# Local attention in a fused transformer block: the result by tokens, normalised once per tile, and layernorm rows split between two engines

## The diff under test

- The values product now has the transposed probabilities as weights and the values as moving side, so its result has tokens on the partitions and 8 x 64 features along the bank.
- Step N is gone: the exponential's sums of all eight heads are kept in `ng`, and `ov` takes one reciprocal of eight columns and multiplies the whole tile, into the first half of `hn`, as bf16. A new step `oq` transposes it back by four products into `pt`, and ScalarE copies that into `oT`. `wo` comes one slot later; for the last tile of a group `oq` and `wo` stand at the head of `a_part`.
- Layernorm rows: of the eight chunks transposed in `l2`, VectorE evicts four and ScalarE four, from two banks of the slot, with a semaphore `hT_act` that the next user of the slot waits for (`turn_a`).
- The norm products `kn` alternate between the banks `pv` and `pt`; all were in `pv`.

```diff
--- before.py
+++ after.py
@@ -142,9 +142,9 @@
         self.count[kind] = s.n + 1
         holds = {"x": ("t" if s.i % 2 == 0 else "v",) if s.i < NWT else (), "f_tr": ("t",), "f_k": ("a",),
                  "f_v": ("a",), "f_r": ("a",), "f_a": ("a",), "f_b": ("a",), "os": ("a",), "ot": ("t",),
-                 "ox2": ("b0", "b1"), "oy": ("v",), "kq": ("a",), "kn": ("v",),
+                 "ox2": ("b0", "b1"), "oy": ("v",), "kq": ("a",), "kn": ("v",) if s.n % 2 == 0 else ("t",),
                  "kr": ("t", "v") if s.n == QK0[s.g] else ("v",), "vp": ("a",), "S": ("a",),
-                 "T": ("t",), "A": ("v",) if s.h == 0 else (), "wo": ("a",), "l2": ("a",), "w1": ("b0", "b1"),
+                 "T": ("t",), "A": ("v",) if s.h == 0 else (), "oq": ("t",), "wo": ("a",), "l2": ("a",), "w1": ("b0", "b1"),
                  "w2": ("b0",) if s.h == 0 else ("b1",), "xt": ("a",), "wx": ("a",)}.get(kind, ())
         if kind == "A" and s.h > 0:
             s.v = self.turn["v"] - 1
@@ -244,7 +244,8 @@
     if f < 2 * NG:
         beats = kv_beats(f + 1) if f + 1 < 2 * NG else []
         at = GT[f][-1]
-        tail = [[("wm", dict(i=at))] + ([("xl", dict(i=at + 1))] if at + 1 < NT else []), [("l1", dict(i=at))], [],
+        tail = [[("oq", dict(i=at))], [("wo", dict(i=at))],
+                [("wm", dict(i=at))] + ([("xl", dict(i=at + 1))] if at + 1 < NT else []), [("l1", dict(i=at))],
                 [("ln", dict(i=at))], [("l2", dict(i=at, g=f))]]
         for step in tail:
             out += step + (beats.pop(0) if beats else [])
@@ -318,8 +319,6 @@
             out.append(("w1c", dict(l=1, i=q)) if q < 8 else ("w2c", dict(l=1, i=q - 8)))
         if 0 <= k - 3 < len(units):
             out.append(("C", dict(i=units[k - 3][0], h=units[k - 3][1])))
-        if 0 <= k - 2 < len(units):
-            out.append(("N", dict(i=units[k - 2][0], h=units[k - 2][1])))
         if k < len(units):
             out.append(("S", dict(i=units[k][0], h=units[k][1])))
         ffn(half)
@@ -337,15 +336,14 @@
             at, h = units[k - 3]
             if h == HEADS - 1:
                 out.append(("ov", dict(i=at)))
-                if at == GT[nxt][-1]:
-                    out.append(("wo", dict(i=at)))
-                else:
-                    first[k + 1] = [("wo", dict(i=at)), ("wm", dict(i=at))]
+                if at != GT[nxt][-1]:
+                    first[k + 1] = [("oq", dict(i=at))]
+                    first[k + 2] = [("wo", dict(i=at)), ("wm", dict(i=at))]
                     if at + 1 < NT:
-                        later.setdefault(k + 1, []).append(("xl", dict(i=at + 1)))
-                    later.setdefault(k + 1, []).append(("l1", dict(i=at)))
-                    later.setdefault(k + 2, []).append(("ln", dict(i=at)))
-                    later.setdefault(k + 3, []).append(("l2", dict(i=at, g=nxt)))
+                        later.setdefault(k + 2, []).append(("xl", dict(i=at + 1)))
+                    later.setdefault(k + 2, []).append(("l1", dict(i=at)))
+                    later.setdefault(k + 3, []).append(("ln", dict(i=at)))
+                    later.setdefault(k + 4, []).append(("l2", dict(i=at, g=nxt)))
                     if f >= 0 and at == GT[nxt][0]:
                         later.setdefault(k + 1, []).append(("rl", dict(i=hi - 1)))
         out += later.get(k, [])
@@ -618,7 +616,7 @@
         lgb = [sbt(f"lgbb{l}", [128, 16], F32) for l in range(2)]
         b1 = [sbt(f"b1b{l}", [128, 44], F32) for l in range(2)]
         sta = sbt("sta", [128, 16], F32)
-        bst = sbt("bst", [128, 24], F32)
+        bst = sbt("bst", [128, 12], F32)
         phc = sbt("phc", [128, 1], F32)
         wqkv = sbt("wqkvb", [128, 12288], BF16)
         wo = sbt("wob", [128, 4096], BF16)
@@ -671,10 +669,11 @@
         pr = [prs[:, 640 * i:640 * i + 640] for i in range(3)]
         na, nb = (prs.bitcast(F32)[0:48, GW * i:GW * i + GW] for i in range(2))
         pT = [sbt(f"pT{i}", [128, 640], BF16) for i in range(2)]
-        ng = sbt("ng", [128, 12], F32)
+        ng = sbt("ng", [128, 28], F32)
         oT = sbt("oT", [128, 4 * OTW], BF16)
         xin = [sbt(f"xin{i}", [128, DIM], F32) for i in range(2)]
         hn = sbt("hn", [128, DIM], BF16)
+        on = hn[:, 0:512]
         hT = sbt("hT", [128, 8 * 388], BF16)
         ms = sbt("ms", [128, NJ * 388], BF16)
         gl = [sbt(f"gl{i}", [128, 388], BF16) for i in range(2)]
@@ -731,13 +730,21 @@
             "o_stat", "o_ln", "o_rstd", "o_apply", "o_edge", "o_cast"))
         s_ph = sem("phase")
         s_kd, s_kx = sem("k_rotated"), sem("k_roots")
-        s_mx, s_nrm, s_av = sem("s_max"), sem("s_norm"), sem("av_done")
+        s_mx, s_av, s_hTa = sem("s_max"), sem("av_done"), sem("hT_act")
         s_lst, s_lln, s_lrs, s_lap = (sem(nm) for nm in ("h_stat", "h_ln", "h_rstd", "h_apply"))
         s_rad0, s_rad, s_xc = sem("rs_b2"), sem("rs_add"), sem("x1_cast")
 
         def slot_a(a):
 
             return pa[a % 2], a // 2
+
+        half_act = {s.a: s.n for s in STEPS if s.kind == "l2"}
+
+        def turn_a(t, s):
+
+            t.wait_ge(free_a[s.a % 2], s.a // 2)
+            if s.a - 2 in half_act:
+                t.wait_ge(s_hTa, half_act[s.a - 2] + 1)
 
         N_C0, N_C1 = 2, 17
 
@@ -1109,7 +1116,7 @@
                     if n == QK0[s.g]:
                         t.wait_ge(s_xT, 32 * (s.g + 1))
                         t.wait_ge(s_wq, 16 * (G.l + 1))
-                    t.wait_ge(free_a[s.a % 2], a)
+                    turn_a(t, s)
                     for c in range(8):
                         mm = t.matmul(ps[:, 0:w], wqkv[:, 1536 * c + f0:1536 * c + f0 + 128],
                                       xTb[:, GW * c + off:GW * c + off + w], start=(c == 0), stop=(c == 7))
@@ -1132,13 +1139,18 @@
                     off, w = (0, G.wd) if s.h else (G.wd - G.qn, G.qn)
                     j = 4 * (1 - s.h) + i
                     t.wait_ge(s_kx, 5 * s.g + 5)
-                    t.wait_ge(free_v, s.v)
-                    t.matmul(pv[:, 0:w], spread[:, 128 * j:128 * j + 128], rhl[:, off:off + w], start=True,
-                             stop=True).then_inc(full_v, 1)
+                    if n % 2 == 0:
+                        t.wait_ge(free_v, s.v)
+                        t.matmul(pv[:, 0:w], spread[:, 128 * j:128 * j + 128], rhl[:, off:off + w], start=True,
+                                 stop=True).then_inc(full_v, 1)
+                    else:
+                        t.wait_ge(free_t, s.t)
+                        t.matmul(ptf[:, 0:w], spread[:, 128 * j:128 * j + 128], rhl[:, off:off + w], start=True,
+                                 stop=True).then_inc(full_t, 1)
                 elif k == "vp":
                     t.wait_ge(s_xT, 32 * (s.g + 1))
                     t.wait_ge(s_wq, 16 * (KVG[s.g].l + 1))
-                    t.wait_ge(free_a[s.a % 2], a)
+                    turn_a(t, s)
                     for c in range(8):
                         mm = t.matmul(ps[:, 0:512], xTb[:, GW * c + 128 * i:GW * c + 128 * i + 128],
                                       wqkv[:, 1536 * c + 1024:1536 * c + 1536], start=(c == 0), stop=(c == 7))
@@ -1147,8 +1159,8 @@
                     X, h = TILES[i], s.h
                     ro = 64 * (h % 2)
                     if h == 0:
-                        t.wait_ge(free_v, BY["kn", QK0[KV0[X.l] + X.g + 1] - 1].v + 1)
-                    t.wait_ge(free_a[s.a % 2], a)
+                        t.wait_ge(free_t, BY["kn", QK0[KV0[X.l] + X.g + 1] - 1].t + 1)
+                    turn_a(t, s)
                     q0 = 388 * (h // 2) + (X.qc if X.m == 128 else 0)
                     for p, kc, w in key_pieces(X):
                         kc += RING * (h // 2)
@@ -1160,7 +1172,8 @@
                     mm.then_inc(full_a[s.a % 2], 1)
                 elif k == "T":
                     X = TILES[i]
-                    t.wait_ge(s_nrm, n + 1)
+                    S = BY["S", n].a
+                    t.wait_ge(free_a[S % 2], S // 2 + 1)
                     t.wait_ge(free_t, s.t)
                     for j in range(X.nk):
                         mm = t.transpose(ptb[:, 128 * j:128 * j + X.m], pr[n % 3][0:X.m, 128 * j:128 * j + 128],
@@ -1168,7 +1181,6 @@
                     mm.then_inc(full_t, 1)
                 elif k == "A":
                     X, h = TILES[i], s.h
-                    ro = 64 * (h % 2)
                     t.wait_ge(free_t, BY["T", n].t + 1)
                     if h == 0:
                         for q, no in enumerate(v_last(X.l, X.g)):
@@ -1176,18 +1188,24 @@
                         t.wait_ge(free_v, s.v)
                     for j in range(X.nk):
                         v0 = 512 * vslot(X.k0 + 128 * j) + 64 * h
-                        mm = t.matmul(pv[ro:ro + 64, 128 * (h // 2):128 * (h // 2) + X.m], vr[:, v0:v0 + 64],
-                                      pT[n % 2][:, 128 * j:128 * j + X.m], start=(j == 0), stop=(j == X.nk - 1),
```

(90 more changed lines are left out.)

## The program it belongs to

```python
def _layer(x, wqkv, qs, ksc, wo, lg, lb, w1, b1, w2, b2):
    h = shift_token(x)                     # second half of the features from the token before
    qkv = h @ wqkv
    q, k, v = jnp.split(qkv, 3, axis=-1)   # 8 heads of 64
    q = l2norm(q) * qs
    k = l2norm(k) * ksc
    q, k = rotary_xpos(q, k)
    o = local_attention(q, k, v)           # window 512, this window and the one before
    x = x + o @ wo
    h = shift_token(x)
    h = (h - mu) / jnp.sqrt(var + 1e-05) * lg + lb
    h = h @ w1 + b1
    a, g = jnp.split(h, 2, axis=-1)
    h = a * jax.nn.gelu(g, approximate=False)
    return x + h @ w2 + b2

def local_attention(q, k, v):
    ...
    sim = jnp.einsum('bhwid,bhwjd->bhwij', bq, bk)       # bq is q * 8
    mask = (i < j) | (i > j + WINDOW) | (j == -1)
    sim = jnp.where(mask, -jnp.finfo(sim.dtype).max, sim)
    attn = jax.nn.softmax(sim, axis=-1)
    out = jnp.einsum('bhwij,bhwjd->bhwid', attn, bv)

def reference(x [4, 4096, 1024], ...):
    x = x + summary_attention(layernorm(x))   # keys and values from means of 64 tokens, 16 heads
    y = layernorm(x)
    for l in range(2):                        # two layers, hidden width 2730
        y = _layer(y, wqkv[l], ..., b2[l])
    return x + y
```

## Baseline

| | |
|---|---|
| times, two runs | 2811.85 and 2965.27 us, median 2888.56 |
| profiled execution | 2803.63 us |
| its span on the slowest core (7) | 2802.1 us; all cores 2770.4 to 2802.1 |
| mean granted TensorE clock | 0.906 to 0.918 |
| TensorE busy | 2247.9 us, 80% |
| VectorE busy | 1441.7 us, 51% |
| ScalarE busy | 856.9 us, 31% |
| GpSimd busy | 372.2 us, 13% |
| chain that ended last | TensorE 61%, DMA 14%, VectorE 11%, issue 6%, ScalarE 2% |

### Profiler output for the unedited kernel

How to read it: one execution, slowest core, us unless ns; L and a number is a source line. 1 busy time by engine, 2 the same in 40 slices (tenths; PEclk the granted TensorE clock), 3 DMA queues, 4 the chain that set the end, 5 groups by cost and what they waited for, 6 DMA issues and landing times.

```text
span 2802.1 us, 44685 instructions; the slowest of 8 cores (2770.4 to 2802.1 us)
## 1 busy us (share of the span) xinstructions
PE 2247.9 (80%) x13872; PEld 1123.0 (40%) x13872; DVE 1441.7 (51%) x3012; ACT 856.9 (31%) x1716; POOL 372.2 (13%) x433
## 2 busy tenths in 40 slices
PE   2258667358888988889987887899898989989988
PEld 1123223123444544445444443344454544445444
DVE  4358556156446455464553634645647455464541
ACT  2223224113323333243431422332323333232320
POOL 0032223000002011020110200202102020010102
PEclk9569889565899999999999998899999999999999
DMA  7879999425266474734528353254253351524323
GB/s 160 178 169 114 144 155 169 74 87 106 77 163 123 137 161 99 190 93 142 139 87 207 88 145 103 78 186 139 85 169 106 107 170 65 182 72 147 110 96 126
DMA packets 125146, 360.94 MB, mean 129 GB/s; under 512 B 20598, under 2 KB 40694, under 8 KB 122680
## 3 DMA queue, kind: packets, MB, share of 16 engines
q1 hardware_dynamic: 100728, 239.47, 28.8%
q0 software_dynamic: 24192, 118.61, 23.1%
HBM read 342.20 MB, written 96.31 MB: 156 GB/s over the span
## 4 chain that ended last, share of the span: by engine, by line
PE 61%; DMA 14%; DVE 11%; issue 6%; DVEq 3%; ACT 2%; SPq 1%; POOL 0%; ACTq 0%; POOLq 0%
PE pg L1225 24%; PE pg L1238 11%; DMA xT_sp<-xfT 8%; PE pa L1114 5%; PE pv L1179 4%; PE pt L1166 4%; DMA wqkvb<-xs 3%; PE pa L1155 3%; PE pa L1194 3%; DMA w1r<-w1b_sp 2%; PE pa L1143 2%; PE pa L1158 2%; DVE hT L1618 2%; DVE xin L1586 1%; DVEq L1401 1%
## 5 line engine op out<-in xcount | busy, mean ns | idle before, releaser
L1225 PE MATMUL pg<-hT,w1r 128*128 128x384 bf16 (+1 forms) x4224 | 721.6, 329 | 23.8 <-DMA w1r<-w1b_sp 21.3
L1225 PEld LDWEIGHTS pg<-hT,w1r 128*128 128x128 bf16 x4224 | 411.2, 98 | 306.9 <-issue 47.6
L1238 PE MATMUL pg<-w2s,ms 128*128 128x512 bf16 (+1 forms) x1672 | 473.9, 393 | 5.7 <-DVE ms L1627 5.7
L1627 DVE SCALAR_TENSOR_TENSOR ms<-pg,b1b,gl 128x384 bf16<-128x384 f32 (+1 forms) x264 | 163.2, 618 | 463.6 <-PE pg L1225 463.6
L1347 ACT ACTIVATE pr<-pa,ng 128x640 bf16<-128x640 f32 (+4 forms) x304 | 229.5, 755 | 482.1 <-DVE ng L1548 459.7
L1367 ACT ACTIVATE gl<-pg,b1b 128x384 bf16<-128x384 f32 (+1 forms) x264 | 153.6, 582 | 547.3 <-PE pg L1225 547.2
L1548 DVE TENSOR_REDUCE ng<-pa 128x1 f32<-128x640 f32 (+4 forms) x304 | 234.4, 771 | 115.4 <-PE pa L1158 111.6
L1179 PE MATMUL pv<-pT,vring 128*64 128x128 bf16 (+1 forms) x1408 | 139.1, 230 | 99.0 <-DVE pT L1567 81.4
L1179 PEld LDWEIGHTS pv<-pT,vring 128*64 128x64 bf16 x1408 | 92.3, 114 | 237.4 <-issue 237.3
L1238 PEld LDWEIGHTS pg<-w2s,ms 128*128 128x128 bf16 (+1 forms) x1672 | 142.7, 100 | 86.0 <-issue 18.0
L973 POOL TENSOR_TENSOR rs<-rs,b2b 128x512 f32<-128x512 f32 (+1 forms) x76 | 96.5, 1272 | 547.8 <-DMA rs<-mid_sp 546.9
(11 more groups left out here) (146 smaller groups left out, 2532.3 us busy)
## 6 DMA issues: line engine op xcount, KB each, us to landing
w1r<-w1b_sp SPq DMA_DIRECT2D x264, 512.0 KB, 4.3
w1b_sp<-w POOLq DMA_DIRECT2D x14, 1536.0 KB, 19.1
mid_sp<-xin POOLq DMA_DIRECT2D x72, 256.0 KB, 2.7
rs<-mid_sp SPq DMA_DIRECT2D x72, 256.0 KB
wqkvb<-xs SPq DMA_DIRECT2D x32, 512.0 KB, 7.0
x2r<-xs SPq DMA_DIRECT2D x22, 512.0 KB, 18.2
xTb<-xT_sp SPq DMA_DIRECT2D x26, 384.0 KB, 5.2
x_sp<-x2r POOLq DMA_DIRECT2D x18, 512.0 KB, 19.0
```

The source lines that it names most:

```text
L1225: mm = t.matmul(pg[:, 512 * q:512 * q + w], w1r[n % RW1][:, 1024 * q + 128 * c:1024 * q + 128 * c + 128], hT[:, 388 * c + c0:388 * c + c0 ...
L1238: mm = t.matmul(pg[0:X.m, 512 * hf:512 * hf + 512], ms[:, 388 * j + q0:388 * j + q0 + X.m], w2s[:, DIM * j + 512 * hf:DIM * j + 512 * hf + ...
L1627: v.scalar_tensor_tensor(out=ms[:, c0:c0 + w], in0=pg[:, 512:512 + w], scalar=b1[l][:, NJ + i:NJ + i + 1], in1=gl[n % 2][:, 0:w], op0=OP.a ...
```

## Timing with the edit

Run time went down by 2.1%.

| | before | after |
|---|---|---|
| median, us | 2811.66 (10 runs) | 2755.43 (11 runs) |
| ratio to before | | 0.9787, 95% interval 0.975 to 0.9824 |
| mean granted TensorE clock by core, profiled execution | 0.906 to 0.918 | 0.884 to 0.902 |

What follows compares the result with a forecast made beforehand. TensorE was taken to bound both halves of a layer group. Terms -60 (attention idle), -50 (norm banks), -28 (values product), +14 (transposes), +12 (last tile) gave -112 us from 2804 to 2812: about 2695 us, range 2640 to 2760.

Steps and rivals of the forecast that it cites:

- the term for the norm banks: Key and query norm products wait 35.7 + 30.0 us for VectorE to empty one bank; alternating banks recovers about 50 us.
- the term of 60 us for the attention stretches: Attention stretches: VectorE falls from 58 to about 43 us, returning 5 of TensorE's 11.8 idle us; 12 groups, 60 us.
- two smaller terms: Values product, 28 us saved, and the last tile's longer chain before w1, 12 us lost.
- TensorE sets the end, and other engines' work counts only through its waits.: Both halves of a layer group: the end moves only by what shortens TensorE's work or its waits there.
- The values product saves 28 us with half the moving columns.: Values product in attention: moving side falls from 128 to 64 columns, 20 ns saved each, 28 us over 1408.
- The new transposes cost 14 us.: Four added transposes for each of 38 tiles, 152 at 91 ns, cost 14 us.
- The last tile's longer chain costs 12 us.: Last tile of a group: extra VectorE, TensorE and ScalarE step before w1; net 1 us lost per group, 12 us.
- The feared way to the other side: ScalarE's in-order releases behind exponentials hold TensorE about 5 us per tile, 190 us: 2885 us; slower by over 2%: 0.02.

## Looking back

### Why the prediction was half right

The main cause of the measured gain is the alternation of the norm products between two PSUM banks. With that part alone the kernel before took 2759.7 us (ratio 0.9832), and with all of the change but that part 2801.1 us (ratio 0.9949), against 0.9787 for the whole change. The largest part of the diff, normalising once per tile by tokens, with the layernorm rows split, gave 0.5%.

The forecast was 2695 us, in a range of 2640 to 2760 us. The 2755 us measured lie inside the range, at its upper end, and the gain is little more than half of the 112 us forecast. That it lies inside is in part luck: the term for the norm banks came true, the term of 60 us for the attention stretches had the wrong sign, and two smaller terms turned out better than forecast and made up for part of that.

Point by point, as the forecast had it:

- *TensorE sets the end, and other engines' work counts only through its waits.* Right. VectorE lost 172 us of work (1441.7 to 1269.5) and the whole kernel 60, and with all of the change but the norm banks VectorE lost as much and the kernel 14.
- *Alternating the banks recovers 50 us.* Right: TensorE's waits for VectorE to empty the bank fell from 65.7 us to 3.5, and the time by 47 us with this part alone. The w1 products then wait 16 us longer for their weights from memory (15.5 to 31.5 us, mean of 8 cores), which accounts for the rest. A late w1 part (22 hidden chunks) showed it at 4.9 us of 75.7.
- *The values product saves 28 us with half the moving columns.* Low. It went from 139.1 to 96.5 us, 43 us; the instruction from 91 to 64 ns, although its weights grew from 64 to 128 columns. TensorE's whole saving is larger, since the groups of its instructions now overlap more (five products were followed by the next transposes 0.14 us behind their start). With all but the norm banks TensorE was busy 61 us less on the median core, where this group and the new transposes by themselves account for 28.
- *The new transposes cost 14 us.* Right, 14.9 us busy.
- *The last tile's longer chain costs 12 us.* Not seen. Before, TensorE waited 21.8 us in 12 places for VectorE's copy ahead of the output product; after, 23.5 us in 12 places for VectorE's normalised tile ahead of the transposes. It is the same wait, once per group.
- *With VectorE down from 58 to 43 us per attention stretch, 60 us of TensorE's idle time come back.* This is the step that failed. VectorE fell to 42.8 us, as said, and TensorE's waits in attention rose. The waits of core 7 for the copies of the transposed probabilities (`pT`), the probabilities, the transposed result and the two scores waits (3.3 and 3.0 us before) sum to 142 us before and 184 us after: 42 us more instead of 60 less.

So the busy time of VectorE was the wrong quantity. What held TensorE was where a wait stands in the order of the engine that copies the next head's probabilities. Before, VectorE's sum and statistics of the tile (1.2 + 1.6 us) stood ahead of its copy for head 1, and its eight chunks of layernorm rows (2.1 us) ahead of the one for head 3, and TensorE idled 1.00 and 1.06 us there. In the changed order the output product comes one slot later, and ScalarE's reciprocal root, which waits for those statistics, comes to stand just ahead of ScalarE's copy for head 2. The root itself takes 0.5 us, but in one tile that I followed ScalarE stood 4.93 us idle ahead of it, and TensorE stood 1.95 us per tile at head 2 on average, in 26 of 37 tiles. Moving the root behind that copy, with no work changed, gave 2699.7 us (ratio 0.9618). The transposed result was a second such wait: it sits in the only transpose bank until ScalarE has ended an exponential, 29.2 us of TensorE's time; with VectorE copying it the kernel took 2729.0 us (0.9712). With both edits the kernel took 2675.2 to 2684.8 us (ratio 0.9522), less than the 2695 us of the forecast. The split of the layernorm rows made no difference by itself: with all eight chunks on VectorE the kernel took 2751.3 us (0.9789): ahead of the values products 15 us of waiting went, and 13 us came up at the w1 products and the scores.

The sum, by the waits and groups of instructions: -62 for the norm waits, +42 for attention's waits, -43 for the values product, +15 for the transposes, together -48 us. The profiled executions differ by 56 us (2796.3 to 2740.8, median core), the ratio says 60. The sum leaves out the greater overlap behind the values product (some 33 us of TensorE's time, by the 61 above), and against it the waits for w1's weights (12 us more in the whole change) and the lower clock; with them it comes to 46 to 56 us, and the last few us are not accounted for.

The clock worked against the change as well, and the forecast had no term for it. TensorE was granted 1.2 GHz after many of the longer gaps (behind 2.57 us of idle time the next stretch ran at 0.50), and the median core of the profiled execution spent 187 us at that level, 141 before. At half speed that is 23 us of work at full clock. Over all executions behind the ratios it is less: the share of the clock that was not granted, times the span, is 267 us on the median core after and 254 before, 13 us. With the root moved the two figures are 147 us and 243 us.

The feared way to the other side, ScalarE holding TensorE in its order, was the right mechanism at well under its size: 1.95 + 0.65 us ahead of the values product and 0.8 us (29.2 over 38) at the transposes, against the 5 us per tile that a slower kernel would have taken.

### What to carry to other kernels

When work leaves an engine that isn't the bottleneck, count the places where the bottleneck waits and ask, for each, what stands ahead of the releasing instruction in that engine's order; busy time does not tell. An instruction that must wait for another engine (here half a microsecond of reciprocal root) should stand behind the copies that free the bottleneck. Shifting one step of a software pipeline by a slot changes which engine's copy it collides with, so look again at every blocking wait after such a shift; and two products in a row that share one PSUM bank with a slow reader are worth a second bank even if each wait is 1 us (here 62 us less of waits, and 47 us of time).

### What the runs showed of the hardware

- A gap of about 2.6 us on TensorE, amid work at full clock, was followed by a stretch at 1.2 GHz: two products with 512 columns took 0.59 us at granted clock 1.00 and 1.06 us behind the gap (L1257, at 2091.81 and 2098.16 us). Such a stretch came with 16 to 20 of the 23 gaps of over 2 us that a core had at that place. So removing a wait can give back more than the wait: one move took away 32 us of idle time at the values products and 20 us of lost clock, and the kernel gained 48 us.
- Halving the moving columns of the values product while doubling its weight columns made it cheaper, 91 to 64 ns an instruction. The forecast had the larger weight load hide more of the gain.
- In the kernel before, VectorE's scaling of the bf16 probabilities took 1.72 us once where 0.39 was usual, with GpSimd's addition running beside it (before, core 7; another one of 0.39 us for measure):

```profile
1991.57 0.39 DVE L1558 TENSOR_SCALAR pr<-pr,ng 128x640 bf16<-128x640 bf16 x1
...
1994.16 1.72 DVE L1558 TENSOR_SCALAR pr<-pr,ng 128x640 bf16<-128x640 bf16 x1
...
1994.40 1.27 POOL L973 TENSOR_TENSOR rs<-rs,b2b 128x512 f32<-128x512 f32 x1
```

  Over all cores of the kernel before, the 1843 of these instructions with 640 columns that ran with no GpSimd operation beside them took 389 ns on average, and the 269 that overlapped one took 807 ns, up to 1.85 us. The Trainium skill, "SBUF — State Buffer", section "SBUF: two separate sides", has VectorE and GpSimd share one port pair under an exclusive lock, which goes to the instruction that starts first, where VectorE's is in a two-port mode or has two inputs in SBUF. The trace agrees in that VectorE's instruction was slow beside GpSimd's, but not on who waits: VectorE's instruction started 0.24 us ahead of GpSimd's, ended 0.21 us behind it and was the one lengthened, while GpSimd's took its usual 1.27 us. No run here isolates it. The scaling is gone in the changed kernel, and its mean of 432 ns was already in the 10.2 us of the forecast.
